# Projection stage of a one-core decoder layer: the decay sums up to the preceding token as a VectorE subtraction, the keys' last product on GpSimd

## What was changed

One of the two running-sum matmuls of each token tile (with the matrix `cum[1]`) is removed. VectorE computes its result in the new function `before` as the first sum minus `lw`, and writes it to the same PSUM place; `before` stands in VectorE's queue between `key_gate` of the first tile and `mix`. The ScalarE exponential over both sums (512 columns) becomes two of 256 columns; the second has a scale for each partition, `later`, which is 0 for the first token of a block of 8 and 1 elsewhere. The last product of the keys moves from VectorE's `keys` to GpSimd, between the two products of `rr`. GpSimd builds two constant matrices and not three (13 steps and not 21).

```diff
                     for t in range(TT):
-                        for n in range(2):
-                            last = pe.matmul(e12_p[t][:, n], cum[n][:], lw[:, t], start=True, stop=True)
-                        last.then_inc(lc, 1)
+                        pe.matmul(e12_p[t][:, 0], cum[0][:], lw[:, t], start=True, stop=True).then_inc(lc, 1)
...
                 def logs(b, s):
-                    wait(act, lc, b * TT)
+                    wait(act, e2_ok, b * TT)
...
                     for t in range(TT):
-                        act.wait_ge(lc, b * TT + t + 1)
+                        act.wait_ge(e2_ok, b * TT + t + 1)
                         act.wait_ge(w_ok, b * TT + t + 1)
                         act.activation(ew_p[:, t], e12_p[t][:, 0], ACT.Exp, scale=-1.0).then_inc(ei_ok, 1)
                         act.wait_ge(ei_ok, b * TT + t + 1)
-                        act.activation(e12_p[t][:], e12_p[t][:], ACT.Exp).then_inc(exp_ok, 1)
+                        act.activation(e12_p[t][:, 0], e12_p[t][:, 0], ACT.Exp)
+                        act.activation(e12_p[t][:, 1], e12_p[t][:, 1], ACT.Exp, scale=later[:, 0:1]).then_inc(exp_ok, 1)
...
+                def before(b):
+
+                    for t in range(TT):
+                        dve.wait_ge(lc, b * TT + t + 1)
+                        dve.tensor_tensor(e12_p[t][:, 1], e12_p[t][:, 0], lw[:, t], ALU.subtract).then_inc(e2_ok, 1)
...
                         dve.tensor_tensor(u[:, t], u[:, t], ew_p[:, t], ALU.mult).then_inc(u_ok, 1)
-                    for t in range(TT):
-                        n = b * TT + t + 1
-                        dve.wait_ge(u_ok, n)
-                        dve.wait_ge(k_cp, n)
-                        dve.tensor_tensor(coef[:, s, t, :, K_], coef[:, s, t, :, K_], hq(u[:, t]), ALU.mult).then_inc(k_ok, 1)
...
                         key_gate(b, s, 0)
+                    if prev:
+                        before(b - 1)
                     if more:
                         mix(b + 1, 1 - s)
...
                         pool.tensor_tensor(hq(rr[:, t]), coef[:, s, t, :, R_], hq(rk_row[:]), ALU.mult).then_inc(rr0_ok, 1)
+                    for t in range(TT):
+                        pool.wait_ge(u_ok, n[t])
+                        pool.wait_ge(k_cp, n[t])
+                        pool.tensor_tensor(coef[:, s, t, :, K_], coef[:, s, t, :, K_], hq(u[:, t]), ALU.mult).then_inc(k_ok, 1)
```

More of the change, by code:

```diff
@@ L40 @@
 EXP_HALF = 0.6065306597126334
-CUMS = 21
+CUMS = 13
 RW = C + 2
@@ L166, in project @@
         ae = sb("ae", [P, TT, C])
-        cum = [sb(f"cum{i}", [P, P]) for i in range(3)]
+        cum = [sb(f"cum{i}", [P, P]) for i in range(2)]
+        later = sb("later", [P, 1])
         cum_m = sb("cum_m", [P, P])
@@ L199, in project @@
         w_ok, ei_ok, lcw = sem("p_w_ok"), sem("p_ei_ok"), sem("p_lcw")
+        e2_ok, first_ok = sem("p_e2_ok"), sem("p_first")
         SS_UP = 2.0 ** 20
@@ L275, in decays @@
                         pe.wait_ge(lw_ok, b * TT + t + 1)
-                        last = pe.matmul(ew_p[:, t], cum[2][:], lw[:, t], start=True, stop=True)
+                        last = pe.matmul(ew_p[:, t], cum[1][:], lw[:, t], start=True, stop=True)
                     last.then_inc(lcw, 1)
                     for t in range(TT):
-                        for n in range(2):
-                            last = pe.matmul(e12_p[t][:, n], cum[n][:], lw[:, t], start=True, stop=True)
-                        last.then_inc(lc, 1)
+                        pe.matmul(e12_p[t][:, 0], cum[0][:], lw[:, t], start=True, stop=True).then_inc(lc, 1)
                 def decay_gate(b, s, t):
@@ L495, in _ @@
                         dve.tensor_scalar(w_lora[:, 0, c, col], lora_raw[:, c, col], omx[:, n, c:c + 1], None, ALU.mult)
-                        last = dve.tensor_scalar(w_lora[:, 1, c, col], lora_raw[:, c, col], mix_w[:, n, c:c + 1], None, ALU.mult)
-                last.then_inc(prep, 1)
+                        dve.tensor_scalar(w_lora[:, 1, c, col], lora_raw[:, c, col], mix_w[:, n, c:c + 1], None, ALU.mult)
+                dve.tensor_reduce(later[:], ident[:].rearrange("p (n k) -> p n k", k=8)[:, :, 0], AX.X, ALU.add).then_inc(first_ok, 1)
+                dve.wait_ge(first_ok, 1)
+                dve.tensor_scalar(later[:], later[:], -1.0, 1.0, ALU.mult, ALU.add).then_inc(prep, 1)
                 def mix(b, s):
@@ L617, in set_to @@
                     pool.wait_ge(cum_ok, count[0])
-                for n in range(2):
+                for n in range(1):
                     set_to(cum[n][:], 1.0)
@@ L628, in _ @@
                     pool.wait_ge(cum_ok, count[0])
-                set_to(cum[1][:].rearrange("p (n k) -> p n k", k=8)[:, :, 0:1], 0.0)
-                set_to(cum[2][:], 0.0)
+                set_to(cum[1][:], 0.0)
                 set_to(cum_m[:], 1.0)
@@ L634, in _ @@
                 for k, dst, base, cm, pattern in ((0, 0, 3, -1, [[8, P // 8]]), (7, 7, -4, 1, [[-8, P // 8]])):
-                    keep(cum[2][:].rearrange("p (n k) -> p n k", k=8)[:, :, dst],
+                    keep(cum[1][:].rearrange("p (n k) -> p n k", k=8)[:, :, dst],
                          cum_m[:].rearrange("p (n k) -> p n k", k=8)[:, :, k], pattern, base, cm)
```

## What the kernel has to compute

```
xr, xw, xk, xv, xa = (hidden_states + delta * x_n for x_n in ...)
r = xr @ W_r
log_w = -softplus(-(tanh(xw @ w_lora_a) @ w_lora_b + w_lora_bias)) - 0.5
k = xk @ W_k
v = xv @ W_v
a = sigmoid(xa @ a_lora_a @ a_lora_b + a_lora_bias)
g = sigmoid(r @ g_lora_a) @ g_lora_b + g_lora_bias
kk = k * k_k / norm of its head
k = k * (1.0 + (a - 1.0) * k_a)
# the recurrence, token by token, for each head:
sa = einsum('bhij,bhj->bhi', S, -kk_t)
S = S * exp(w_t) + sa * (kk * a)_t + v_t * k_t
o_t = einsum('bhij,bhj->bhi', S, r_t)
```

## The kernel as it stood

| what | value |
|---|---|
| time, median of 3 runs | 3422.92 us |
| the profiled execution's own time | 3421.83 us |
| its span | 3420.3 us |
| TensorE busy over the span | 92% |
| first 580 us: TensorE / VectorE / ScalarE / GpSimd busy | 529.16 / 473.89 / 355.68 / 360.51 us |
| first and last `leave_key` copy (L377) | 33.6 and 453.8 us |

### Its profile

The page is one execution under the profiler, slowest core; times in us unless marked ns, Lnnn a source line. Parts: engine busy times, 40 slices in busy tenths (PEclk is TensorE's granted clock), DMA queues, the critical chain, the costliest instruction groups (busy, mean ns, idle before and its releaser), DMA issues. The chain is left out here.

```text
span 3420.3 us, 48961 instructions
## 1 busy us (share of the span) xinstructions
PE 3139.9 (92%) x13398; PEld 1891.3 (55%) x13399; DVE 2486.1 (73%) x4326; ACT 970.8 (28%) x2134; POOL 1948.1 (57%) x1967
## 2 busy tenths in 40 slices
PE   7999969999999999999949999999959999999992
PEld 6888834444444444444426666666636666666661
DVE  5888879999999999999938999999843223223226
ACT  5888830000000000000016666565521111111111
POOL 4566678888888888888834555555532222222220
PEclk9999989999999999999969999999979999999996
DMA  4555431111111111111032333333322223223236
GB/s 120 172 175 184 166 137 59 58 49 49 49 54 71 49 49 49 51 68 49 31 114 76 107 107 95 101 104 113 98 90 43 45 45 46 45 45 46 45 46 204
DMA packets 248174, 282.59 MB, mean 83 GB/s; under 512 B 71488, under 2 KB 225600, under 8 KB 244032
## 3 DMA queue, kind: packets, MB, share of 16 engines
q1 hardware_dynamic: 200640, 222.12, 20.6%
q0 software_dynamic: 25728, 34.75, 6.0%
q10 hardware_dynamic: 21760, 25.17, 2.2%
HBM read 153.64 MB, written 128.33 MB: 82 GB/s over the span
## 5 line engine op out<-in xcount | busy, mean ns | idle before, releaser
L790 POOL TENSOR_TENSOR sc_z<-sc_ou,sc_coef 128x512 f32<-128x512 f32 x510 | 538.1, 1055 | 187.7 <-DVE sc_ou L806 187.7
L856 PE MATMUL sc_state<-sc_z,nident 128*128 128x512 f32 x1020 | 544.5, 615 | 41.1 <-POOL sc_z L790 40.5
L1785 POOL DMA_INDIRECT x_d<-e_y,e_to x136 | 212.0, 1559 | 597.2 <-ACT e_y L1766 575.4
L769 POOL TENSOR_TENSOR sc_x<-sc_coef 128x512 f32<-128x512 f32 x512 | 540.1, 1055 | 9.9 <-DMA sc_coef<-coef_d 9.9
L856 PE MATMUL sc_state<-sc_x,ident 128*128 128x512 f32 x1024 | 525.0, 595 | 18.8 <-POOL sc_x L769 18.5
L806 DVE TENSOR_REDUCE sc_ou<-sc_prod 128x64 f32<-128x1024 f32 x510 | 486.7, 954 | 17.5
L1800 DVE COPY e_h_t<-e_ht_p 128x512 f32<-128x512 f32 x136 | 94.0, 691 | 418.4 <-PE e_ht_p L1731 418.4
L856 PEld LDWEIGHTS sc_state<-sc_z,nident 128*128 128x128 f32 x1020 | 174.1, 188 | 359.4 <-POOL sc_z L790 291.0
L907 ACT COPY sc_ou<-sc_o_p 128x128 f32<-128x128 f32 x64 | 13.9, 269 | 1258.7 <-PE sc_o_p L861 1258.7
L839 DVE TENSOR_TENSOR sc_prod<-sc_state,sc_coef 128x1024 f32<-128x1024 f32 x256 | 312.7, 1221 | 48.9 <-DMA o_d<-sc_ou 16.7
L861 PEld LDWEIGHTS sc_o_p<-sc_r_prod,ident 128*128 128x128 f32 x1024 | 194.5, 190 | 212.4 <-issue 208.4
(11 more groups left out here) (246 smaller groups left out, 5479.0 us busy)
## 6 DMA issues: line engine op xcount, KB each, us to landing
coef_d<-coef SPq DMA_DIRECT2D x64, 768.0 KB, 4.4
sc_coef<-coef_d SPq DMA_DIRECT2D x32, 1536.0 KB, 6.1
e_x<-xs_d SPq DMA_DIRECT2D x136, 128.0 KB, 2.0
bg_in<-bg_d SPq DMA_DIRECT2D x32, 512.0 KB, 3.9
m_send_row<-x_d SPq DMA_DIRECT2D x64, 256.0 KB, 3.1
x_in<-in_x_dram SPq DMA_DIRECT2D x32, 256.0 KB, 5.2
bg_d<-gate SPq DMA_DIRECT2D x64, 128.0 KB, 1.7
bg_d<-bonus SPq DMA_DIRECT2D x64, 128.0 KB, 3.9
```

The lines of the kernel that those rows point to most:

```text
L769: ins = pool.tensor_tensor(wide(x[:, r % 2, h]), by_i(coef[:, slot(r, V_)].rearrange("p (h f i) -> p h f i", h=HQ, f=2)[:, :, h]), by_j(co ...
L790: pool.tensor_tensor(wide(z[:, h]), by_i(ou[:, U_AT, :, h]), by_j(coef[:, slot(r, B_)]), ALU.mult).then_inc(z_ok[h], 1)
L856: return pe.matmul(state[h][:], weights[:], src, start=start, stop=True, skip_group_check=True)
L1785: pool.indirect_dma_start(x2_d, bass.IndirectOffsetOnAxis(to[:, m, 0:1], 0), y[:, s], None, compute_op=ALU.add).then_inc(added, 16)
```

## Expected

The prediction took the projection's loop through the coefficients' store, not TensorE, as the bound. About 0.47 us added in each of some 31 iterations gave 15 us, to 3438 us, between 3421 and 3454.

## Timing with the edit

The edit hardly moved the run time (+0.28%).

The changed kernel takes 3434.95 us, the median of 8 runs, against 3423.66 us for the kernel before in the same session: a ratio of 1.0028, with a 95% interval of 1.0017 to 1.0039. By the medians it is slower by 11.3 us, by the ratio by about 10 us. Two of the ten executions with the subtraction alone, further down, took 11315 and 15089 us; they are left out, and its time is the median of the other eight.

The account below looks back on a forecast made before the run.

Parts of the forecast that it names:

- The main reading: Projection: the store loop, every 13.41 us, is slower than gapless TensorE, every 13.37 us; TensorE's saving of at most 0.95 us counts nothing.
- The exponential in two pieces of 256 columns: ScalarE in the projection: splitting the 512-column exponential (0.58 us) delays the second tile by an estimated 0.17 us an iteration.
- The keys' product on GpSimd: Projection's store loop: two tiles take 2 x 0.73 us on GpSimd instead of 2 x 0.42 on VectorE; counted 0.3 us.
- the two sides of this: Keys' products: the second ends perhaps 0.5 us later; against that, the first starts at once and the tiles' transfers overlap.
- VectorE's trade of two products for two subtractions: VectorE in the projection: same-size operations keep its sum; counted nothing, as TensorE runs further ahead and delivers input sooner.
- The way to the other side: Projection: TensorE paces both loops; up to 0.8 us an iteration returns, about 25 us, to 3398 us; faster by over 0.2%: 0.13.

## Looking back

### Why the prediction was right, and where a size was off

The change makes the kernel slower by 11 us (3423.66 to 3434.95 us, a ratio of 1.0028), because it lengthens by 0.29 us an iteration the loop that paces the projection, and that loop doesn't pass through TensorE. The loop runs from the landing of a store of coefficients to ScalarE's copy of the keys and the exponentials queued behind it, on to the products and to the next store: 13.42 us before, 13.71 us after, in a stage of 32 entries. The two parts of the change lengthen it separately: with the subtraction and the split exponential alone, and with the keys' product moved alone, an iteration took 13.56 us each time, against 13.41 us before.

- The main reading was that TensorE, busy without a gap, isn't the bound, since its matmuls came every 13.37 us and the store's loop every 13.41 us. It holds. With one running sum left out of the kernel before and nothing put in its place, an iteration stayed at 13.41 us and the time at 0.9997 of before. In the changed kernel TensorE waits 0.85 us an iteration for ScalarE: the saving turned into a wait.
- The exponential in two pieces of 256 columns was counted at 0.17 us an iteration. It cost 0.15 us: from the keys' copy to VectorE's first product 2.58 us against 2.43. With the subtraction alone, which brings that split, an iteration took 13.56 us. No run had the split without the subtraction.
- The keys' product on GpSimd was counted at 0.3 us; this is the term that was mis-sized. It cost 0.14 us: with that move alone an iteration took 13.56 us. The first product ends 0.14 us later, because it takes 0.73 us instead of 0.42 but starts as soon as its factor is there. The second ends 0.64 us later, and none of that came through: the second store goes out only 0.75 or 0.99 us after the first in either kernel, when the second product has ended, and from the issue of the first store to the next keys' copy both kernels take 6.37 us. The forecast had named the two sides of this and set 0.3 us between them; it lacked that issue interval.
- VectorE's trade of two products for two subtractions ahead of the mix was counted at nothing, since TensorE would deliver their input sooner. The price holds: the subtraction alone costs no more than the split exponential explains. The reason is only half of it. VectorE does wait for that input, 8.7/19 = 0.46 us an iteration in the changed kernel, and this costs nothing because VectorE then still waits 0.3 us for ScalarE before its first product.
- Not foreseen: the last entries, where nothing overlaps any more, take 2.50 us longer from the last keys' copy to the last store. One interval near the start grew by 1.48 us, of which 1.20 us came with the subtraction alone and 0.28 us with the moved product alone; why there, no run shows. So 15 us were forecast, from 0.47 us in each of 31 iterations, and 11 us came: 0.29 us in each of 27 iterations, that 1.48 us, and this end, less 1.08 us of an earlier start that didn't come back with the subtraction alone, which has the same constants to build. That the forecast of 3438 us lies only 3 us off is partly luck: the term that was too large and the ones not foreseen offset each other.
- The way to the other side, that TensorE paces after all and gives 25 us back, is ruled out by the run that leaves out one running sum and puts nothing in its place (0.9997 of before). But the saving isn't worthless in itself. When the exponentials were put ahead of the wait for the store, in both kernels, the changed one ran at 13.04 us an iteration against 13.38, and was 5.75 us faster (3416.47 against 3422.22 us). VectorE's queue seems to set the 13.04 us; no run isolated that.

### What to carry to other kernels

An engine without a gap may still only be catching up: compare the start-to-start time of its work with that of the other loop over many iterations, here 13.37 against 13.41 us, before counting what a lighter load on it brings. Its busy time doesn't settle it: TensorE was shown busy for 230.00 of 230 us with the keys' product moved alone, at an iteration of 13.56 us. Price a moved or split instruction by what comes to the first thing released behind it, here the first of two stores; the second product's delay of 0.64 us cost nothing, because the second store goes out at least 0.75 us after the first anyway. When relieving an engine turns into a wait of that engine, look at which queue stands behind which wait: putting the exponentials ahead of the wait for the store made the same change a gain.

### What the runs showed of the hardware

TensorE's granted clock falls at the end of the projection in both kernels, but in the changed one it fell while the last matmuls ran, and in the kernel before only after them. Busy times of that end, first two stretches of the kernel before, then one of the changed kernel (length, then busy us and instructions of TensorE's matmuls, its weight loads, VectorE, ScalarE and GpSimd; TensorE's granted clock is third from the end):

```profile
456.00:460.00 4.00, 2.83 (x12) 2.20 (x12) 2.84 (x7) 3.65 (x12) 3.49 (x6) 1.00 1.02 366
...
460.00:464.00 4.00, 0.00 (x0) 0.00 (x0) 3.52 (x10) 0.17 (x1) 4.00 (x6) 0.67 0.24 85
```

```profile
464.00:468.00 4.00, 3.38 (x8) 2.46 (x8) 1.31 (x4) 2.31 (x9) 4.00 (x7) 0.57 1.03 368
```

The matmuls of the block's sums at that place and those ahead of them, in the timeline of the kernel before and of the changed one:

```profile
451.44 1.99 PE L300 MATMUL rv_p<-w_rkv,mixed 128*128 128x256 f32 x8 [0.53 <-ACT coef L386]
456.30 1.10 PE L276 MATMUL ew_p<-lw,cum 128*128 128x256 f32 x4 [2.86 <-ACT lw L353]
```

```profile
459.68 1.99 PE L300 MATMUL rv_p<-w_rkv,mixed 128*128 128x256 f32 x8 [1.54 <-ACT coef L387]
464.54 2.04 PE L278 MATMUL ew_p<-lw,cum 128*128 128x256 f32 x4 [2.87 <-ACT lw L353]
```

Both stand behind an idle time of the same length, 2.86 and 2.87 us (the one before that differs, 0.53 and 1.54 us), yet four matmuls took 1.10 us at the granted clock 1.00 (2.4 GHz) and 2.04 us in the stretch at 0.57, most of it at 1.2 GHz. The clock fell under the last matmuls also with one running sum left out (0.62 from 456 to 460 us), with the keys' product moved alone (0.66 from 459.5 to 464.5 us), with the subtraction alone (0.58 from 462 to 466 us) and in the changed kernel with the reorder (0.58 from 445 to 449 us), but in the kernel before with the reorder it stayed at 1.00 (456 to 460 us). With one running sum left out, the stretch from the last keys' copy to the last store took 0.64 us longer than in the kernel before, although the iterations were as long. What decides when the clock falls, no run shows. How much of the 2.50 us at the end is due to this, and how much to the queues, no run separates.
